# Weights of the next pair sent one iteration earlier, and half of an output projection moved from the grams to the inverse's last hop

### What is the reference?

```python
def _forward(hidden_states, Wq, Wk, Wv, conv_q, conv_k, conv_v, Wf1, Wf2, Wb, A_log, dt_bias, Wg, bg, o_norm_w, Wo):
    x = hidden_states
    q = _short_conv(x @ Wq, conv_q); k = _short_conv(x @ Wk, conv_k); v = _short_conv(x @ Wv, conv_v)
    q = _l2norm(q.reshape(B, T, H, Dk)); k = _l2norm(k.reshape(B, T, H, Dk))
    beta = jax.nn.sigmoid(x @ Wb)
    g = (x @ Wf1 @ Wf2).reshape(B, T, H, Dk)
    g = -jnp.exp(A_log)[:, None] * jax.nn.softplus(g + dt_bias.reshape(H, Dk))
    gexp = jnp.exp(g)
    def step(S, inp):
        q_t, k_t, v_t, ge_t, b_t = inp
        S = S * ge_t[..., None]
        kv = jnp.einsum('bhk,bhkv->bhv', k_t, S)
        S = S + jnp.einsum('bhk,bhv->bhkv', k_t, (v_t - kv) * b_t[..., None])
        return (S, jnp.einsum('bhk,bhkv->bhv', q_t, S) * scale)
    ...
    gate_o = (x @ Wg + bg).reshape(B, T, H, Dv)
    on = o * jax.lax.rsqrt(jnp.mean(o * o, -1, keepdims=True) + EPS) * o_norm_w
    on = on * jax.nn.silu(gate_o)
    return on.reshape(B, T, H * Dv) @ Wo
...
x = _layernorm(x + _L0_attn_ref(x, ...), axis=-1)
```

### Which lines change?

SyncE: in iteration n of its loop it sends the projection weights of pair n+1, not of pair n, ahead of its wait for the output projection of pair n-2. PE: the output projection of the first head of pair n-1 stands after the cross product of the inverse's last hop, ahead of its inverse product, and no more between the second and third gram. The second head's stays in the grams. The work is the same.

```diff
@@ block.sync
         for n in range(PAIRS):
-            if n >= 1:
-                pair_weights(n)
+            if n < LAST:
+                pair_weights(n + 1)
             if n >= 2:
                 sp.wait_ge(*s_wo.at(n - 2, HEADS))
             sp.dma_start(w_out[n % 2][:, :, :], W["Wo"][n * PW:(n + 1) * PW, :].rearrange("(e p) d -> p e d", p=P)).then_inc(s_wout[n % 2].sem, 16)
@@ grams(m, n)
             gram(m, 2)
             if n is not None:
                 read_state(n)
-            if n is not None and n >= 1:
-                project_out(n - 1, 0)
             gram(m, 3)
             if n is not None:
                 v_odd(n); q_sumsq(n)
@@ block.tensor, the loop over n
             project(m, 1, 0); project(m, 1, 1); inverse_32(n)
             project(m, 0, 0); project(m, 0, 1); cross_64(n)
             project(m, 3, 0); inverse_64(n); project(m, 3, 1); cross_128(n)
+            if n >= 1:
+                project_out(n - 1, 0)
             inverse_128(n)
             grams(m, n)
```

### Where does the old version spend its time?

How to read it: one execution, slowest core, us unless ns; L and a number is a source line. 1 busy time by engine, 2 the same in 40 slices (tenths; PEclk the granted TensorE clock), 3 DMA queues, 4 the chain that set the end, 5 groups by cost and what they waited for, 6 DMA issues and landing times. The chain is left out here.

```text
span 608.3 us, 15200 instructions; the slowest of 8 cores (592.4 to 608.3 us)
## 1 busy us (share of the span) xinstructions
PE 525.5 (86%) x6146; PEld 400.1 (66%) x6146; DVE 326.6 (54%) x891; ACT 233.8 (38%) x578; POOL 136.6 (22%) x240
## 2 busy tenths in 40 slices
PE   7689989688999978988797999998978688887995
PEld 5467767475686756767464888885435577776663
DVE  2478786486667757667413321213235666776222
ACT  2637373373536537255222211113533223323331
POOL 0262625125253422524200000000001312222000
PEclk9859897789879789788899999999999999999988
DMA  7800000302002020110600653200991000000000
GB/s 184 250 27 2 4 3 2 97 2 99 2 3 97 2 99 2 55 45 3 227 1 0 223 194 108 100 0 8 318 328 38 2 0 1 1 2 0 2 0 17
DMA packets 24077, 38.70 MB, mean 64 GB/s; under 512 B 4420, under 2 KB 17480, under 8 KB 22344
## 3 DMA queue, kind: packets, MB, share of 16 engines
q1 hardware_dynamic: 24008, 37.73, 19.3%
HBM read 37.46 MB, written 0.26 MB: 62 GB/s over the span
## 5 line engine op out<-in xcount | busy, mean ns | idle before, releaser
L254 POOL TENSOR_TENSOR KQ<-KQ,tot 128x128 f32<-128x128 f32 (+1 forms) x112 | 63.1, 580 | 103.0 <-PE psum L368 84.8
L326 PE MATMUL psum<-xT,w_proj 128*128 128x256 f32 x256 | 72.3, 427 | 2.5 <-DMA w_proj<-in_Wqkvg 2.5
L823 DVE TENSOR_TENSOR KQP<-KQP,tot 128x256 f32<-128x256 f32 x96 | 49.0, 551 | 33.6 <-issue 17.8
L1171 PE MATMUL psum<-xT,moe_w_in 128*128 128x256 f32 x288 | 66.0, 387 | 0.0
L1171 PEld LDWEIGHTS psum<-xT,moe_w_in 128*128 128x128 f32 x288 | 55.6, 194 | 8.4 <-issue 0.7
L326 PEld LDWEIGHTS psum<-xT,w_proj 128*128 128x128 f32 x256 | 50.8, 210 | 11.4 <-issue 3.2
L59 PE MATMUL psum<-table 128*128 128x384 f32 x122 | 46.6, 510 | 8.2 <-PEq L52 5.6
L1233 DVE TENSOR_TENSOR moe_hid<-moe_th,psum 128x256 f32<-128x256 f32 x32 | 13.4, 421 | 58.0 <-ACT moe_th L1209 57.9
L368 PEld LDWEIGHTS psum<-KQP,KQ 128*32 128x32 f32 (+1 forms) x1472 | 29.1, 129 | 23.2 <-issue 13.3
L368 PE MATMUL psum<-KQP,KQ 128*32 128x32 f32 (+2 forms) x1472 | 38.6, 223 | 4.5 <-POOL KQ L254 3.4
L1573 POOL TENSOR_TENSOR mha_qk<-mha_turned,mha_crossed 128x256 f32<-128x256 f32 x32 | 23.2, 724 | 73.0 <-DVE mha_crossed L1630 73.0
(11 more groups left out here) (282 smaller groups left out, 1023.4 us busy)
## 6 DMA issues: line engine op xcount, KB each, us to landing
w_proj<-in_Wqkvg SPq DMA_DIRECT2D x7, 1024.0 KB, 6.2
moe_w_in<-in_moe_gate SPq DMA_DIRECT2D x8, 512.0 KB, 4.4
moe_w_in<-in_moe_up SPq DMA_DIRECT2D x8, 512.0 KB, 5.3
moe_w_down<-in_moe_down SPq DMA_DIRECT2D x8, 512.0 KB, 6.7
w_out<-in_Wo SPq DMA_DIRECT2D x8, 256.0 KB, 4.2
mha_wq<-in_wq SPq DMA_DIRECT2D x1, 2048.0 KB, 10.0
mha_wk<-in_wk SPq DMA_DIRECT2D x1, 2048.0 KB, 16.4
mha_wv<-in_wv SPq DMA_DIRECT2D x1, 2048.0 KB, 22.3
```

What stands on the lines that cost most here:

```text
L254: pool.tensor_tensor(k, k, by, ALU.mult).then_inc(s_kr.sem, 1)
L326: ins = pe.matmul(head(bk, e), w_proj[n % 2][:, m, k, e * P:(e + 1) * P], xT[:, k, :], start=(k == 0), stop=(k == 1))
L823: dve.tensor_tensor(kq, kq, by, ALU.mult).then_inc(s_kq.sem, 1)
L1171: ins = pe.matmul(bank[i % IN][:, m * TB:(m + 1) * TB], w_in[s][:, m, k, f * P:(f + 1) * P], xT[:, k, :], start=(k == 0), stop=(k == 1))
```

### What were the times without the change?

| what | before |
|---|---|
| time, median of 3 | 611.13 us (608.12 to 612.72) |
| profiled execution: its own time / span of its slowest core | 610.04 us / 608.3 us |
| spans of the 8 cores | 608.3, 603.0, 592.4, 603.6, 607.6, 600.5, 592.9, 603.5 us |
| mean granted TensorE clock of the cores | 0.916 to 0.927 |
| busy share of core 0: PE, PE weight load, DVE, ACT, POOL | 86%, 66%, 54%, 38%, 22% |
| KDA phase on core 0 | about the first 328 us |

### What happened to the run time?

Run time went down by 3.0%.

The changed kernel takes 596.19 us (median; 591.57 to 603.61) beside 611.92 us for the kernel before (608.12 to 635.16). The ratio is 0.9695, with a 95% interval of 0.9607 to 0.9783: faster by some 3%. In a second comparison it took 596.73 us against 616.45 us, ratio 0.9767 (0.9667 to 0.9867): faster too, though this interval alone doesn't settle whether by over 2%. The medians are over all executions; the ratios leave out the slow ones, in which the cores of one die ran longer at a lower granted clock.

The account below looks back on a forecast made before the run. TensorE was taken to set the pace in the changed stage, idling for decay weights. Waits 10.5, clock 3, DVE's lag minus 1.5 and moved head 1 us sum to 13 us: from 611.1 to 598 us, range 591 to 605.

Parts of the forecast that it names:

- The landing waits go altogether: Before nearly every pair's projections from pair 3 on: PE's idle wait for decay weights vanishes, 10.5 us on the slowest core.
- The clock behind the long waits gives 3 us more: Projections behind long weight waits run partly at the lower clock; about 1 us for each of some three waits, 3 us.
- DVE's lag takes 1.5 us back: At PE's earlier start DVE still finishes the previous output's gate, so part of a wait becomes one on DVE: 1.5 us lost.
- The moved head gives 0.2 us per pair, 1 us in all: Output projection moved from grams to PE's idle for ACT: costs about 0.3 us, returns perhaps 0.5; six times 0.2, about 1 us.
- The strongest way to the other side: Grams at lower clock more often, last hop delayed: 1.5 us more in six pairs, DVE-bound start, near 613 us; no own chance.

### Why was the prediction right in its time and wrong in two of its terms?

The forecast was 598 us, by a sum of 13 us; the kernel took 596.2 us. The range, 591 to 605 us, held. The time came out better than its terms did: one was far too small, and others made up for part of it.

**Main cause.** Two things made the kernel faster, both inside the loop over pairs, where an iteration fell from 36.23 to 32.80 us. TensorE (PE) no longer waits for the decay weights to land, and the moved matmuls cover an idle spot in the last hop of the inverse, which keeps the granted clock longer at its upper level in the grams behind it. With the earlier sending of the weights alone an iteration took 34.40 us; with both it took 32.80 us, and 33.32 us in a second execution. Over five iterations the weights give 9.2 us and the head 5.4 to 8.0 us. The phase ended 16.4 us earlier, 10.5 us of it with the weights alone, and behind it nothing got faster.

**"The landing waits go altogether": right.** They were 9.8 us on the mean core and are zero, and with the weights' order changed alone the phase ended 10.5 us earlier. The reason given, that the transfer stood in the queue behind a wait for a late output projection, held: it is now issued 36 us ahead of its use.

**"The clock behind the long waits gives 3 us more": taken back at another place.** With the weights' order alone the mean clock in the loop was 0.85 to 0.89, as it had been (0.86 to 0.89), and the gain was the waits and no more. Four matmuls did take 2.08 us after waits of 4.43 and 3.71 us, but the rows didn't order by the wait's length: it was 2.07 us after 2.11 us of waiting and 1.18 us after 2.32 us. In the first 12 us of an iteration the time at the lower clock did go, from 2.7 to 0.5 us, as the step had it. But it rose from 6.2 to 8.1 us behind the last hop of the inverse, where the clock fell in any case. Covering the waits of the kernel before with 3.2 us of filler matmuls did bring the clock to 0.90 to 0.92 and paid for about 1.2 us of the filler per pair, so the wait had its price; taking the wait away didn't earn it, as long as the hop let the clock fall.

**"DVE's lag takes 1.5 us back": about right.** The wait appears ahead of the last hop, 0.8 us in many iterations. Summed over five iterations it is 2.3 us per core in the changed kernel and 1.0 us before, 1.3 us more. Delaying PE by 3.23 us at the pair's start cost 2.8 us in undisturbed iterations (no other stall, clock 1.00), so 0.4 us per pair is what DVE's lag absorbs. Beside it came issue stalls that the forecast didn't have, idle times in which PE waits for nothing that the profile shows: 3.8 us per core against 1.0 us before.

**"The moved head gives 0.2 us per pair, 1 us in all": five to eight times too small, and for the wrong reason.** The step counted only PE's work: about 0.3 us more in the hop, 0.5 us less in the grams. The accounts of work were fair: the head fills the wait in the hop, and its leaving the grams saves 0.2 us there at the upper clock. But what it is worth lies in the clock. With the weights sent early and the hop left idle, PE waits 0.82 us for DVE and then 0.47 us for ACT, the granted clock falls to 0.50 and stays there for 7 to 11 us of grams; a full iteration then takes 34.1 us. With filler matmuls in that hop, and the head left where it was, the clock is 1.00 through the same stretch in half of the iterations, which then take 31.6 us, and falls later and for 4 us only in most others. On the mean the filler took the iteration from 34.40 to 32.62 us, as far as the change itself does (32.80 us), and the kernel to a ratio of 0.9679 with the kernel before; the change's own ratio beside the same runs was 0.9767. The head moved alone, with the weights sent as before, shows the same on the six cores whose clock was undisturbed: the time at the lower clock behind the hop went from 6.2 to 2.8 us. So the head's new place matters above all because something stands there, and little because the grams are rid of it.

**The strongest way to the other side pointed the wrong way.** That case had the grams fall to the lower clock more often once they have less PE work. Time at the lower clock went from 9.1 to 3.2 us per iteration. The grams' clock was set mostly by the idle spot ahead of them. What is left, 2.9 us per iteration, begins mostly some 4 us behind the hop, and no run shows what sets it off.

That the time fell near the forecast is luck in part: 3 us too much for the clock behind the landing waits and some 3 us of new stalls stand against 4 to 7 us too little for the hop. By the ratio, 18.7 us were gained (611.9 x 0.0305) where 13 were forecast.

The Trainium skill, "TensorE: Matmul & The Clock Gate", section "A second HAM failure mode: psum-queue depth-cycling", says that short idles between groups of matmuls can be enough to make the clock swing between its two levels. The traces agree: with 0.82 and 0.47 us of idle in one hop the clock fell behind it pair after pair, and 1.1 us of matmuls in the place of the second brought the time at the lower clock there from 8.1 to 1.8 us per iteration.

**Open.** The time of the whole kernel with only one part of the change could not be told from that of before, since untouched stages ran up to 24 us longer on some cores; the verdict on the parts rests on the iterations and on the end of the phase. Why the kernel with the weights sent early and filler in the hop ended the phase 5 to 6 us earlier than the change did is settled only in part. It had fewer issue stalls in the loop (1.9 us per core against 3.8 and 5.7 us) and behind it, from 265 us on (0.9 us against 3.5 and 2.8 us), and no run tells why. The shares of the two parts rest on one profiled execution each, and two of the changed kernel differ by 0.5 us per iteration.

### What carries over to other kernels?

Look for the places where the engine that sets the pace idles twice in a short time, and price them by the granted clock of the stretch behind them, not by their own length: here 0.5 us of idle, behind one of 0.8 us, cost about 2 us of slower work. Work that is needed anyway is the best filler for such a spot, and a run with dummy matmuls there tells in one go whether the clock is what it is worth. A transfer should stand in its queue ahead of any wait that isn't its own; what is won by it is the wait itself, and the clock behind it only if no later idle spot takes it back.

### What did the runs show of the hardware?

The long stalls of PE put down to issue come while a large transfer is under way. With the weights sent one pair ahead, those of over 1 us in the loop begin nearly always 5.7 to 6.0 us after SyncE issued the 1 MB transfer, at the start of a pair, and last up to 4.3 us; in the kernel before, the longest in the loop is 1.05 us and none begins there. But the kernel before has such stalls too, behind its loop, where SyncE sends the weights of the next block. On its core 3:

```profile
286.16 0.47 SPq L1113 DMA_DIRECT2D moe_w_in<-in_moe_gate  x1
...
295.97 0.37 PE L392 MATMUL psum<-X,U 32*32 32x32 f32 x9 [4.58 <-issue]
```

The stall begins at 291.4 us, 5.2 us after the first of these transfers, and on three more of its cores the distance is the same within 0.1 us. The transfer alone doesn't fix it: in the two kernels with filler ahead of the projections it is mostly 9.0 to 9.1 us there. DMA queues of the changed kernel (second comparison), core 3, from 111.5 to 112 us, that is within the stall that ran from 110.1 to 114.4 us:

```profile
q1 hardware_dynamic: 40, 0.03, 19.8%
q8 instruction: 1, 0.02, 11.8%
```

In the 2 us ahead of the stall, from 108 to 110.1 us, the weights took the DMA engines in full:

```profile
q1 hardware_dynamic: 57, 0.47, 98.0%
```

So a block of instructions of 0.02 MB came in only at the end of the weights, and PE went on 2.4 us later. The Trainium skill, "Runtime: NRT & Kernel Launch", section "Instruction fetch mechanics", says that each engine's sequencer fetches its instructions over a DMA queue in blocks of 16 KiB, and that the cost of crossing a block is mostly hidden. The block's size agrees with the row; the cost here was not hidden, up to 4.3 us. That the weights hold the instructions up is read from the coincidence in time; it was not isolated by a run. With 3.23 us of filler at the start of the pairs, and the weights sent early, the waits for issue in the loop fell from 3.8 to 0.4 us per core. In the kernel before the transfer ran at the same place, but PE stood still for it anyway, so part of the landing wait seems to have turned into these stalls.
